# Token sums of the attention stage taken from TensorE to GpSimd, in a fused three-stage transformer block

## What was changed

The one-column products of attention's blocks are gone. GpSimd copies the first normalized tile into a float32 row per partition (`acc`, 128x1024) and adds each of the other 31 tiles to it, one add after the store of that tile; it waits for each add to end. In pass two, after group 13, eight float32 products with a column of 0.5 sum `acc` over its 128 partitions, and VectorE scales that straight into `m_bf`. The gate net's three layers move from after groups 13, 16, 19 to after 16, 19, 21. `acc` lies on the second half of `w2`, which GpSimd therefore loads again from DRAM once the sum is taken; the second layer of pass two's first cycle waits for it. ScalarE's normalization waits for the add of the tile that it overwrites.

```diff
--- before.py
+++ after.py
@@ -82,6 +82,7 @@
 P_SUMS = {20: 4, 24: 5, 25: 6}
 P_LAST = 12
 STATE_AFTER_Q = [(), (0, 1), (2, 3), (4, 5), (6, 7), (8, 9), (10, 11), (12, 13, 14, 15)]
+GATE_AT = (16, 19, 21)
 MEMORY_AHEAD = [((2, 0), (2, 1)), ((3, 0),), ((3, 1),)]
 QK_ORDER = ["qk"] + ["kq"] * (NB - 1)
 
@@ -237,7 +238,8 @@
         return nc.alloc_sbuf_tensor_at(name, shape, dt, offset=off), off
 
     w1, _ = sb("w1", [128, 2, DT, 512], BF16)
-    w2, _ = sb("w2", [128, DT, 512], BF16)
+    w2, w2o = sb("w2", [128, DT, 512], BF16)
+    acc, _ = sb("acc", [128, D], F32, w2o + 4096)
     w3, _ = sb("w3", [128, 4, 256], BF16)
     w4r, _ = sb("w4r", [128, 2, 128], BF16)
     gw3r, _ = sb("gw3r", [128, 2, 128], BF16)
@@ -407,6 +409,8 @@
     zmn_ok = sig("zmn_ok")
     sbf_ok = sig("sbf_ok")
     lin_ok = sig("lin_ok")
+    acc_ok = sig("acc_ok")
+    w2c_ld = sig("w2c_ld")
     tkl_ok = sig("tkl_ok")
     tql_ok = sig("tql_ok")
     tqa_ok = sig("tqa_ok")
@@ -523,6 +527,8 @@
             for kt, et in steps:
                 if kt % 2 == 0 and et == 0:
                     te.wait_ge(*h1_ok.at((ph, b, k, kt // 2)))
+                if (ph, b, k, kt, et) == ("C", 0, 0, 4, 0):
+                    te.wait_ge(*w2c_ld.at("w2"))
                 i = te.matmul(out=ps[:, bks[et], :], lhsT=w2[:, kt, et * 128:(et + 1) * 128],
                               rhs=ffn[ph]["h1"][:, kt, :], start=(kt == 0), stop=(kt == DT - 1))
                 if kt == DT - 1:
@@ -552,7 +558,7 @@
             bk = take(("G", ph, layer))
             if layer == 1:
                 te.wait_ge(*gw_ld.at(ph))
-                te.wait_ge(*msum_ok.at(ph))
+                te.wait_ge(*(msum_ok.at(ph) if ph == "A" else freed_at(("M", "B", NB - 1))))
                 for et in range(4):
                     for dt in range(DT):
                         i = te.matmul(out=ps[:, bk, et:et + 1], lhsT=g1[:, dt, et * 128:(et + 1) * 128],
@@ -620,6 +626,15 @@
                                   lhsT=xtok_tile(ph, b, tt)[:, dt * 128:(dt + 1) * 128],
                                   rhs=onesz[:, 0:1], start=(tt == 0), stop=(tt == NTT - 1),
                                   skip_group_check=True)
+            i.then_inc(bank_full[bk], 1)
+
+        def sum_over_tokens():
+
+            bk = take(("M", "B", NB - 1))
+            te.wait_ge(*acc_ok.at((NB - 1, NTT - 1)))
+            for dt in range(DT):
+                i = te.matmul(out=ps[:, bk, dt:dt + 1], lhsT=acc[:, dt * 128:(dt + 1) * 128],
+                              rhs=half[:, 1:2], start=True, stop=True, skip_group_check=True)
             i.then_inc(bank_full[bk], 1)
 
         def scores(b):
@@ -821,8 +836,6 @@
                 if split(b) and which == "k" or b == NB - 1 and which == "q":
                     for g in range(8):
                         value_group(b, g)
-                if b > 0 and which == "k":
-                    token_sums("B", b - 1)
             if b == 0:
                 memory_out(b, 0, 0)
                 memory_out(b, 0, 1)
@@ -851,10 +864,10 @@
 
         for g in range(NG):
             uv_group("C", 0, g)
-            if g == 11:
-                token_sums("B", NB - 1)
-            if g in (13, 16, 19):
-                gnet("C", (13, 16, 19).index(g) + 1)
+            if g == 13:
+                sum_over_tokens()
+            if g in GATE_AT:
+                gnet("C", GATE_AT.index(g) + 1)
         for b in range(LAST):
             for k in range(3):
                 cycle("C", b, k)
@@ -874,8 +887,8 @@
                 s.wait_ge(*full_at(("M", "P", NB - 2)))
             elif ph == "B":
                 s.wait_ge(*(xn3_st[tt].at(b - 1) if b > 0 else xn2_st[tt].at(NB - 1)))
-                if b > 0 and tt == 0:
-                    s.wait_ge(*full_at(("M", "B", b - 1)))
+                if b > 0:
+                    s.wait_ge(*acc_ok.at((b - 1, tt)))
             elif b >= P_ROOMS:
                 s.wait_ge(*full_at(("M", "P", b - P_ROOMS)))
                 if b >= P_TURNED + P_ROOMS:
@@ -1308,7 +1321,13 @@
             v.tensor_copy(out=macc[:, :, b], in_=ps[:, bk, 0:DT]).then_inc(bank_free[bk], 1)
 
         def mean_of_tokens(ph):
-            v.wait_ge(*freed_at(("M", "P" if ph == "A" else "B", NB - 1)))
+            if ph == "C":
+                bk, use = banks.at(("M", "B", NB - 1))
+                v.wait_ge(bank_full[bk], use + 1)
+                v.tensor_scalar(out=m_bf[:, :], in0=ps[:, bk, 0:DT], scalar1=2.0 / SEQ, scalar2=None,
+                                op0=ALU.mult).then_inc(bank_free[bk], 1)
+                return
+            v.wait_ge(*freed_at(("M", "P", NB - 1)))
             step(v.tensor_reduce(out=msum[:, :], in_=macc[:, :, :], axis=AX.X, op=ALU.add))
             v.tensor_scalar(out=m_bf[:, :], in0=msum[:, :], scalar1=1.0 / SEQ, scalar2=None,
                             op0=ALU.mult).then_inc(*msum_ok.up(ph))
@@ -1628,9 +1647,8 @@
                     if split(b) and which == "q":
                         for g in STATE_AFTER_Q[et]:
                             state_add(b, 0, g)
-                if b > 0 and which == "k":
-                    token_sums("B", b - 1)
                 if split(b) and which == "k":
+                    v.wait_ge(*freed_at(("QK", "k", b, DT - 1)))
                     step(v.tensor_tensor(out=zf[:, :], in0=zf[:, :], in1=zacc[:, 0, :], op=ALU.add))
                     v.tensor_copy(out=zmn[:, :, 2], in_=zf[:, :]).then_inc(*zmn_ok.up((b, 1)))
             if split(b):
@@ -1762,8 +1780,7 @@
 
         for g in range(NG):
             uv_group("C", 0, g)
-            if g == 11:
-                token_sums("B", NB - 1)
+            if g == 14:
                 mean_of_tokens("C")
         feature_sums("C", 1)
         coupling_offset("C")
@@ -1899,6 +1916,18 @@
                                     scalar1=sc[:, m, tt:tt + 1], scalar2=sc[:, a, tt:tt + 1],
                                     op0=ALU.mult, op1=ALU.add)
             i.then_inc(*tqp_ok.up((b, tt)))
+
+        def add_tile(b, tt):
+
+            x = xtok[:, tt, :]
+            g.wait_ge(*xn_ok.at(("B", b, tt)))
+            if b == 0 and tt == 0:
+                g.wait_ge(*full_at(("L2", "A", NB - 1, 2, 3)))
+                i = g.tensor_copy(out=acc[:, :], in_=x)
+            else:
+                i = g.tensor_tensor(out=acc[:, :], in0=acc[:, :], in1=x, op=ALU.add)
+            i.then_inc(*acc_ok.up((b, tt)))
+            g.wait_ge(*acc_ok.at((b, tt)))
 
         def last_couplings():
 
@@ -2004,7 +2033,11 @@
                 store_tile("B", b, tt)
                 if tt > 0:
                     store_normalized("B", b, tt - 1)
+                    add_tile(b, tt - 1)
             store_normalized("B", b, NTT - 1)
+            add_tile(b, NTT - 1)
+        g.wait_ge(*full_at(("M", "B", NB - 1)))
+        g.dma_start(out=w2[:, 4:8, :], in_=cw2[:, 4:8, :]).then_inc(*w2c_ld.up("w2", 16))
         for b in range(LAST):
             couplings("C", b)
             if b == LAST - 2:
```

## The computation

```python
def _layernorm(x): m = mean(x, -1); v = var(x, -1); return (x - m) / sqrt(v + 1e-5)

def _ffn(x):
    # gc: a small net on the mean over ALL tokens
    global_context = x.mean(axis=1, keepdims=True)
    gf = _global_net(global_context, gc_w1, gc_b1, gc_w2, gc_b2, gc_w3, gc_b3)
    out = x
    for _ in range(3):
        tf = _coupling_net(out, cn_w1, cn_b1, cn_w2, cn_b2, cn_w3, cn_b3, cn_w4, cn_b4)
        coupling = 0.1 + adaptive_range * (0.7 * gf + 0.3 * tf - 0.5) * 2.0
        out = out + coupling * _twist(out)      # _twist permutes and negates quarters of the features
    return out

x = x + 0.5 * _ffn(_layernorm(x))
x = x + _attention(_layernorm(x))               # causal linear attention with chunk state, plus a memory term
x = x + 0.5 * _ffn(_layernorm(x))
```

## Where the time went without the edit

| | before |
|---|---|
| time, median of 3 | 1656.7 us (1656.11 to 1690.02) |
| the profiled execution's own time | 1652.79 us |
| its span, slowest core | 1651.2 us (cores 1643.2 to 1651.2) |
| TensorE (PE) busy | 1557.3 us, 94% |
| VectorE (DVE) busy | 1067.0 us, 65% |
| ScalarE (ACT) busy | 945.3 us, 57% |
| GpSimd (POOL) busy | 340.1 us, 21% |
| chain of waits that ended last | PE 74%, DVE 9%, issue 5%, ACT 5%, DMA 3%, POOL 2% |
| granted TensorE clock, mean per core | 0.986 to 0.989 |

### One profiled run, no edit

The page is one execution under the profiler, slowest core; times in us unless marked ns, Lnnn a source line. Parts: engine busy times, 40 slices in busy tenths (PEclk is TensorE's granted clock), DMA queues, the critical chain, the costliest instruction groups (busy, mean ns, idle before and its releaser), DMA issues.

```text
span 1651.2 us, 28253 instructions; the slowest of 8 cores (1643.2 to 1651.2 us)
## 1 busy us (share of the span) xinstructions
PE 1557.3 (94%) x8135; PEld 733.8 (44%) x8284; DVE 1067.0 (65%) x1988; ACT 945.3 (57%) x1451; POOL 340.1 (21%) x874
## 2 busy tenths in 40 slices
PE   5888999999999799999999999999999999999995
PEld 2443444444434344444444444444444444444453
DVE  6967676466565675747475675757365567776677
ACT  3775678785787624352524152433515677777775
POOL 2540233321323320101111020201020010111135
PEclk9999999999999999999999999999999999999998
DMA  9676156364197872242324133332332114444215
GB/s 219 181 227 128 45 122 189 78 161 109 45 205 163 261 182 56 88 114 84 121 72 134 40 138 55 125 65 90 87 121 58 26 52 129 112 119 116 87 55 205
DMA packets 162021, 192.44 MB, mean 117 GB/s; under 512 B 116944, under 2 KB 124112, under 8 KB 160592
## 3 DMA queue, kind: packets, MB, share of 16 engines
q1 hardware_dynamic: 140768, 111.18, 25.9%
q0 software_dynamic: 21104, 79.44, 16.8%
HBM read 100.16 MB, written 78.64 MB: 108 GB/s over the span
## 4 chain that ended last, share of the span: by engine, by line
PE 74%; DVE 9%; issue 5%; ACT 5%; DMA 3%; POOL 2%; DVEq 0%; ACTq 0%; POOLq 0%; SPq 0%; another core or an unknown queue 0%
PE ps L526 14%; PE ps L608 13%; PE ps L514 10%; PE ps L672 7%; PE ps L597 6%; PE ps L687 6%; PE ps L705 5%; PE ps L536 4%; PE ps L583 3%; PE ps L637 2%; PE ps L691 2%; DVE bnq L1230 1%; DMA x_ring<-hs 1%; DMA x_d<-xr 1%; PE ps L545 1%
## 5 line engine op out<-in xcount | busy, mean ns | idle before, releaser
L526 PE MATMUL ps<-h_a,w 128*128 128x512 bf16 x752 | 172.8, 383 | 12.0 <-ACT h_a L948 10.2
L896 ACT ACTIVATE xtok<-xr,st_nmr,st_r 128x1024 bf16<-128x1024 f32 x32 | 39.7, 1240 | 230.3 <-POOL st_nmr L1833 229.9
L526 PE MATMUL ps<-h_c,w 128*128 128x512 bf16 x659 | 149.5, 379 | 6.1 <-ACT h_c L948 5.4
L1113 ACT ACTIVATE ebuf<-ps 128x512 bf16<-128x512 f32 x128 | 75.7, 594 | 134.1 <-PE ps L608 130.3
L514 PE MATMUL ps<-xt,w 128*128 128x512 bf16 x499 | 131.6, 382 | 2.3 <-DVE w L1291 1.6
L1789 POOL TENSOR_SCALAR tmp<-mv 128x1 f32<-128x1 f32 (+2 forms) x56 | 13.0, 232 | 571.1 <-DVE mv L1233 569.3
L1122 ACT ACTIVATE s_bf<-s_f 128x512 bf16<-128x512 f32 x208 | 120.7, 618 | 11.9 <-PE ps L691 11.9
L526 PEld LDWEIGHTS ps<-h_a,w 128*128 128x128 bf16 x768 | 74.3, 98 | 107.9 <-issue 23.0
L1584 DVE TENSOR_TENSOR s_f<-s_f,ps 128x512 f32<-128x512 f32 x192 | 119.6, 680 | 0.3
L672 PE MATMUL ps<-wmo,sq 128*128 128x512 bf16 x498 | 117.6, 381 | 0.7
L608 PE MATMUL ps<-xt,wq_sb 128*128 128x512 bf16 x499 | 116.0, 379 | 0.8
(11 more groups left out here) (260 smaller groups left out, 2962.3 us busy)
## 6 DMA issues: line engine op xcount, KB each, us to landing
x_d<-xr POOLq DMA_DIRECT2D x64, 512.0 KB, 4.2
xr<-x_d SPq DMA_DIRECT2D x60, 512.0 KB, 3.8
x_ring<-hs SPq DMA_DIRECT2D x32, 512.0 KB, 8.8
xr<-hs SPq DMA_DIRECT2D x32, 512.0 KB, 5.3
xn_d<-xtok POOLq DMA_DIRECT2D x64, 256.0 KB, 4.4
out<-xr POOLq DMA_DIRECT2D x24, 512.0 KB, 3.0
sk_d<-sk SPq DMA_DIRECT2D x7, 1024.0 KB, 5.0
out<-xr SPq DMA_DIRECT2D x8, 512.0 KB, 2.9
```

Source lines behind the costliest of these rows:

```text
L526: i = te.matmul(out=ps[:, bks[et], :], lhsT=w2[:, kt, et * 128:(et + 1) * 128], rhs=ffn[ph]["h1"][:, kt, :], start=(kt == 0), stop=(kt == ...
L1113: s.activation(out=ebuf[:, n % 2, :], in_=ps[:, bk, :], func=AF.Exp).then_inc(*e_ok.up(n))
```

## A guess before measuring

TensorE was taken to set attention's time: about 8 us removed, 1 to 1.5 us added back, about 6.5 us saved, with 0 to 2 us of waiting at the end; forecast 1651 us, 8 times in 10 between 1645 and 1658.

## Timing with the edit

Change in run time: -0.37%.

The kernel with the change takes 1651.61 us against 1656.39 us, each the median of all seven executions: about 5 us faster. The ratio, 0.9963 with a 95% interval of 0.9948 to 0.9977 (4 to 9 us), compares only the executions in which neither die was slowed at a lower granted clock.

| us, median of 8 cores | before | after | difference |
|---|---|---|---|
| start to first query product of attention | 527.75 | 528.2 | +0.45 (untouched stage; single cores 524.7 to 532.9) |
| attention, first query product to last output product | 700.25 | 694.55 | -5.7 |
| from there to the end (pass two) | 419.15 | 419.4 | +0.25 |
| span | 1647.9 | 1642.95 | -4.95 |

The account below looks back on a forecast made before the run.

Parts of the forecast that it names:

- What a run of products costs: TensorE in attention: each removed run of 32 one-column products holds it about 1.0 us, so eight give back about 8 us.
- What the float32 products cost: Eight float32 products on one column, once, were estimated to add back 1 to 1.5 us on TensorE.
- 0 to 2 us of waiting at the end: At the end two more GpSimd adds queue ahead of the new float32 products, which wait 0 to 2 us.
- What an add costs: GpSimd, 32 adds of 128x1024: some 4 us each by columns of a one-input operation; 2.5 to 4 us expected.
- Whom the adds delay: Tile 1's add precedes tile 3's statistics; a 3 us add moves ScalarE's normalization about 2 us, caught up within key products.
- The keys' margin: Transposed keys, issued at 720.28 for 5.91 us, wanted at 730.99: margin 2 to 4 us, of which 1 us goes.
- The other side: Adds take about 8 us; keys come late in six blocks, about 2 us each; final sum waits 10 us; near 1672 us.
- The reload: GpSimd's reload of half of W2, 7.6 us for such a piece, should land before its first use.

## Review

### Why the forecast of 1651 us held, and which of its terms did not

The main cause of the gain is TensorE's own time. The removed one-column products stood in its stream with no idle time around them, and each run of 32 held it for 0.81 us. With the products put back beside GpSimd's adds, attention took 700.25 us again, as in the kernel before, instead of 694.55 us, and the whole kernel 1656.9 us. With the adds left out instead, it took 695.4 us, no less than with them. So the gain is the products' time, and the adds cost next to nothing: with them three of the eight cores have one block that is 0.2 to 0.8 us longer, and without them none.

Point by point:

- **What a run of products costs.** The forecast took 1.0 us for each of eight, 8 us in all. That was the 0.94 us that the timeline shows for the group, rounded up for its start; but the shown length overlaps with the neighbours (the value products ahead, begun at 712.92 and shown for 13.98 us, end at 726.90, and the group began at 726.73). From block period to block period (90.55 to 89.74 us) a run held TensorE for 0.81 us, so seven in attention give 5.7 us and all eight, at the same price, 6.5 us.
- **What the float32 products cost.** Forecast 1 to 1.5 us; the eight products that sum the accumulated row at the end (16 instructions in the trace) held TensorE from 1241.68 to 1243.38, 1.70 us. With the eighth run of old products gone there, the second layer of pass two began 1.0 us later than before. Both terms missed to the same side: the saving was 6.5 us as forecast and is 6.5 - 1.7 = 4.8 us as measured, against 4.95 us between the cores' median spans and 4.8 us between the median times.
- **Why the time still came out at 1651.6 us against 1651 us forecast.** In part this was luck. The forecast also held 0 to 2 us of waiting at the end, of which it put in about 1 us, and only 0.16 us of new waiting shows there. The waiting that did not come made up for part of the saving that was missing.
- **What an add costs.** Forecast 2.5 to 4 us by the columns of a one-input operation; measured 2.14 us. The Trainium skill, GPSIMD Engine Reference, section 3.1, gives 4497 ns for a float32 add over 2048 columns; half of that, an estimate of 2.25 us, is near the 2.14 us here, where one input is bfloat16.
- **Whom the adds delay.** The forecast saw the statistics behind an add and ScalarE's normalization waiting for them. That happened: ScalarE waited 1.74 us there in one block, where it had been 0.36 us. It did not see VectorE. The bfloat16 minimum on the exponentials, 0.29 us long, ran up to 2.73 us beside an add, and in a block three of them took 5.7 us together (1.53 + 1.53 + 2.66). With the adds cut to 8 columns it was back at a mean of 295 ns, so the adds are the cause. The Trainium skill, SBUF — State Buffer, section "Who interferes with whom", says that VectorE in a two-port fast mode and GpSimd take one pair of SBUF ports in turn: the one that issues first has it for its whole instruction, and the other waits. The trace agrees in that the minimum ends 0.15 us behind the add, while VectorE's evictions and statistics kept their length. No row tells in which mode the minimum ran, and the recorded starts do not bear out the order: the minimum of 2.66 us starts at 712.19, its add at 712.56. So the hold is shown, and the ports as its reason are not.
- **The keys' margin.** Forecast: the transposed keys lie ready 2 to 4 us ahead of their use, and 1 us of that goes. The margin was sized right, 3.4 us from landing to first use (median of eight cores, six blocks each), though the figures given with it make 4.8 us (720.28 + 5.91 to 730.99): the 5.91 us shown for the transpose end ahead of its landing, which came 7.9 us after the issue. What the adds take of the margin was sized too low. With the adds it was 1.3 us, and with the adds cut to 8 columns 3.9 us, so they took 2.6 us. The issue of the transpose came 3 us nearer to its use (10.7 us ahead in one block before, 7.65 us after); some of that came back because the transfer landed 6.3 us after its issue instead of 7.8 us (medians of the same cores and blocks). The forecast had no such term, and it is luck: with 1.5 us less, almost none of the margin would have been left. Why it landed sooner stays open; it did so with the adds cut, too. TensorE waited 0.4 us for the keys in the whole attention stage of the slowest core. VectorE and ScalarE caught up under the 64 value products of each middle block, 13.8 us in which VectorE has little else to do.
- **The other side.** The forecast named slow adds that make the keys late, with about 2 us of waiting a block, 10 us at the final sum and 1672 us. Adds did not take 8 us. Made twice for every tile (4.3 us), they lengthened attention by 26.5 us and pass two by 7.8 us in the one execution made: the mechanism was real and each wait dearer than priced. On one core TensorE waited 3.1 to 4.3 us for the keys in five blocks, and after three of these waits it ran some of its next products at half clock (granted 0.50 after the wait of 3.78 us).
- **The reload.** Forecast to land in time; it landed 5.2 us after its issue, 4 us before the second layer of pass two began.

### What to carry to other kernels

Price a group of small products by the start of the work behind it, or by the period of the loop with and without it; its length in the timeline counts the overlap with its neighbours (0.94 us shown, 0.81 us held). Before work goes to an idle GpSimd, look in the same stretch for short VectorE operations like the bfloat16 minimum here and give each of them the length of the GpSimd operation beside it; then ask how far what they feed is from being late, from its landing and not from its issue. Here that distance was 3.4 us and fell to 1.3 us, which was enough by a hair: single adds were all but free, and doubled ones cost 34 us (26.5 in attention, 7.8 in pass two).

### What was not expected of the hardware

- A VectorE minimum of 0.29 us on bfloat16 data waits for the end of a GpSimd operation beside it, of one input as of two: up to 2.73 us beside adds of 2.14 us, up to 1.54 us beside copies of 1.05 us, at most 0.39 us beside adds of 8 columns. Two short GpSimd operations cost VectorE less than one of their joint length: 11 us with copies, 31 us with adds, as fewer minima were held (9 against 19 of 128) and each for the copy that ran. Some of the held ones show a start ahead of GpSimd's own (712.19 against 712.56 us) and still end 0.15 us after it, so the recorded starts do not tell which engine was first.
- With doubled adds, a wait of 3.78 us on TensorE was followed by about 5 us at half clock (granted 0.50, 1.2 of 2.4 GHz, from 734.4 to 739.5 us; 1.00 before the wait and after that stretch), so the wait cost more than its own length. Not every wait was: of the five on that core, those of 3.78, 4.29 and 3.11 us were, and those of 3.16 and 3.32 us were not.
